# Turning the attention rows of the last batch two steps behind the scores

## The chip, the cores and the metric

The kernel runs on one core of one Trainium2 chip. The metric is the device time of one execution in microseconds (us); smaller is better. The five engines have their own instruction streams: TensorE (PE in the profile), VectorE (DVE), ScalarE (ACT), GpSimd (POOL) and SyncE (SP). They meet only at semaphores.

## The reference

Input `x` is (4, 256, 128), the context is (4, 256, 128). Everything is float32. The first half is cross attention with 16 heads of 8 columns, a causal mask and relative position scores; the second is a mixture of 8 experts of which each token takes two.

```python
q, k, v = heads(LN(x) @ Wq.T + bq), heads(ctx @ Wk.T + bk), heads(ctx @ Wv.T + bv)
attn = (q @ k.T + skew(q @ Er.T)) / sqrt(8)          # (4, 16, 256, 256), causal
x = x + softmax(attn) @ v
n = LN(x)
gate = softmax(n @ gate_w);  keep the two largest of 8, divide by their sum
h = relu(n @ W1[e] + b1[e])                          # 8 experts, 128 -> 256
x = x + sum over e of gate[e] * (h @ W2[e] + b2[e])
```

## The kernel before

The 1024 query rows are cut into 32 **blocks** of 32 rows (`BLOCKS`), 8 for each of the 4 batches; block n has the number k = n % 8 in its batch and looks at the first 32(k+1) keys. Four blocks make a **tile** of 128 rows, u = 0 to 7. A block holds all 16 heads of its rows in four groups of 8 rows, so that a score tile is 128 partitions (8 rows by 16 heads) by four groups by its keys.

The attention is one loop over n that every engine runs in its own stream. In step n

- PE does `scores(n)` (L821), which writes one of two score banks `sc[n % 2]` and so waits until block n - 2 has been exponentiated. It then does `values(u)` where `VALUES_AT` says so (the product of a finished tile's probabilities with v, into `tile_ps`), then `turn(m)` for each m in `TURN_AT[n]` (L872: transposes block m's rows through the banks `pt`, and waits until block m is exponentiated), and then the steps of `TILE_AT[n]` for the tiles behind (L911), all of which use the one bank `tile_ps`.
- DVE does `maxima(n)` (L1320), then `turned_out(m)` (copies the turned rows of the first 128 keys to `probsT`), then the steps of `TILE_AT[n]`, and in some steps the tables for the expert routing.
- ACT does `exponents(n)` (L1151): four groups, and between the second and the third, `values_out(u)` and `act_out(m)` (the turned rows of keys above 128). It may not write `probs[n % 3]` before block n - 3 is turned.

With `LAG = 1`, `TURN_AT[n]` is block n - 1. A block with k below 4 has one unit to turn, one with k of 4 or more has two, of up to four transposes each. Blocks 24 to 31 are the last batch. Their loop carries these steps for tile pair 2 (tiles 4 and 5): step 24 `VALUES_T` of tile 4, step 26 `values(5)`, step 28 `VALUES_T` of tile 5, step 29 `LN2_T` (transposes the rows that `norm2`, L1363, has normalised; it sits between the residual and the experts). `values(6)` stands in step 29, ahead of the turn and of `LN2_T`; the latter waits for ACT to have copied `values(6)` out of `tile_ps`. On DVE step 24 also holds `row_table`, step 27 `result_rows` and step 29 `pick`.

The residual of tile 5 on DVE ends with `var_eps` (L1360). POOL's stream waits for it in `power(2)` (L698), raises it to the power -0.5, and only then issues `load_slots` (L724): 15 indirect DMAs that gather the rows of the 15 expert slot tiles of batches 0 and 1, two to a pair, eight pairs. SP loads the weights of the same 15 slot tiles meanwhile (L644).

After the loop the streams are written out by hand. PE's begins: `turn_slots(0)`, `turn_slots(1)` (L945; a pair's rows transposed into `prep_ps`), `slot_hidden(0)`, `slot_hidden(1)`, `turn(31)`, the `GATE` step of pair 2, `VALUES_T` of tile 6, `turn_slots(2)`, `turn_slots(3)`, `values(7)`, `slot_expert(0)`, and then the other slot pairs and the 16 dense expert steps (8 experts for each of batches 2 and 3). `turn_slots(1)` waits for DVE's copy of pair 0 (`slots_out`, L1489), `turn_slots(3)` for the gathered rows of slot tiles 6 and 7.

Of the kernel before, what the change touches and what calls it, by code (L numbers as in the profile page):

```python
# [34 lines left out]
B, S, D, H, DH = 4, 256, 128, 16, 8  # L35
E, HID = 8, 256
P = 128
TILES = B * S // P
# [3 lines left out]
BLOCKS = B * S // BLOCK  # L42
PER_BATCH = S // BLOCK
# [80 lines left out]
LAST_BLOCK = [max(n for n in range(BLOCKS) if TILE_OF[n] == u) for u in range(TILES)]  # L124
# [22 lines left out]
LAG = 1  # L147
# [7 lines left out]

TURN_AT = {n: [n - LAG] if n >= LAG else [] for n in range(BLOCKS)}

UNITS_BEFORE = [0]  # L160
for _n in range(BLOCKS):
# [39 lines left out]


VALUES_AT = {LAST_BLOCK[_u] + 1 + LAG + _u % 2: _u for _u in range(TILES - 1)}
TILE_AT = [[] for n in range(BLOCKS)]
for _j in range(B - 1):
    TILE_AT[LAST_BLOCK[2 * _j] + 4 + LAG].append((_j, VALUES_T, 2 * _j))
# [15 lines left out]
def copied_count(b, step):  # L222

    return done_count(b, step) - len(ROWS_STEPS) * b
# [7 lines left out]
def tiles_before(j):  # L232

    return 2 * j + min(j, ROUTED)
# [7 lines left out]
def build(nc, t):  # L242
    ctx = ExitStack()
    with ctx:
# [168 lines left out]
        def value_step(b):  # L413

            return V_Q if b else KV
# [347 lines left out]
        def _(pe):  # L763
# [127 lines left out]
            def values(u):  # L891

                b, s = divmod(u, 2)
                last_unit = UNITS_BEFORE[LAST_BLOCK[u] + 1] - 1
                pe.wait_ge(turned_copied, copies_count(last_unit, False))
                if s:
                    pe.wait_ge(act_copied, copies_count(last_unit, True))
                if u == 0:
                    pe.wait_ge(filled, 3)
                else:  # L900
                    pe.wait_ge(pv_used, u)
                pe.wait_ge(prep_copied, copied_count(b, value_step(b)))
                for m in range(H // 4):
                    for c in range(s + 1):
                        for q in range(4):
                            mm = pe.matmul(tile_ps[VW * q:VW * (q + 1), P * m:P * (m + 1)],  # L906
                                           v_one[:, 2 * b + c, 4 * m + q, :], probsT[:, s + c, 4 * m + q, :],
                                           start=(c == 0), stop=(c == s), tile_position=(0, VW * q))
                mm.then_inc(pv_done, 1)

            def tile(j, step, u):  # L911
                last = JOBS[j][-1]
                if step == VALUES_T:
                    pe.wait_ge(pv_copied, u + 1)
                    if u % 2 == 0 and j:
                        pe.wait_ge(tile_copied, tiles_before(j))
                    for m in range(H // 4):
                        mm = pe.transpose(tile_ps[:, P * m:P * (m + 1)], pv_sb[:, u % 2, m, :], ident)  # L918
                elif step == LN2_T:
                    if j + 1 < B:  # L920
                        pe.wait_ge(pv_copied, last + 2)
                    pe.wait_ge(xn2_ready, j + 1)
                    for i, u in enumerate(JOBS[j]):
                        mm = pe.transpose(tile_ps[:, P * i:P * (i + 1)], xn2[:, u, :], ident)
                elif step == GATE:
                    pe.wait_ge(tile_copied, tiles_before(j) + 1)
                    pe.wait_ge(gate_loaded, 16)
                    for i in range(len(JOBS[j])):
                        mm = pe.matmul(tile_ps[:, E * i:E * (i + 1)], xn2T[:, j % 2, i, :], gate_sb[:, :],
                                       start=True, stop=True)  # L930
                elif step == COUNT:
                    pe.wait_ge(tile_copied, tiles_before(j) + 2)
                    pe.wait_ge(chosen_ready, j + 1)
                    width = len(JOBS[j]) * E
                    pe.matmul(tile_ps[:, 0:width], tri, member[:, JOBS[j][0]:last + 1, :].rearrange("p t e -> p (t e)"),
                              start=True, stop=False)
                    mm = pe.matmul(tile_ps[:, 0:width], ones,
                                   prior[:, JOBS[j][0]:last + 1, :].rearrange("p t e -> p (t e)"),
                                   start=False, stop=True)
                    if j == ROUTED - 1:  # L940
                        mm = pe.matmul(tile_ps[:, width:width + E], ones, prior[:, last + 1, :],
                                       start=True, stop=True)
                mm.then_inc(tile_done, 1)

            def turn_slots(p):  # L945

                w = len(pair_tiles(p))
                need = 16 * w
                pe.wait_ge(slots_loaded[p], need)
                if p == 0:  # L950
                    pe.wait_ge(rows_copied, 4 * B)
                elif p < 3:
                    pe.wait_ge(slots_copied, p)
                elif p == 3:
                    pe.wait_ge(exp_done, BLOCKS)
                else:
                    pe.wait_ge(slots_copied, p - 1)
                for s, i in enumerate(pair_tiles(p)):
                    mm = pe.transpose(slot_x_ps(p)[:, P * s:P * (s + 1)], slot_rows(i), ident)
                mm.then_inc(slots_turned, 1)  # L960

            def slot_hidden(p):

                pe.wait_ge(slots_copied, p + 1)
                pe.wait_ge(weights_loaded[p], 16 * len(pair_tiles(p)))
                if p < 2:
                    pe.wait_ge(exp_done, BLOCKS - 1)
                else:
                    pe.wait_ge(slot_relu_done, p - 1)
                for s, i in enumerate(pair_tiles(p)):  # L970
                    for c in range(2):
                        mm = pe.matmul(h_ps[p % 2][:, s, P * c:P * (c + 1)], weights(i)[:, P * c:P * (c + 1)],  # L972
                                       slots_T[:, p % 2, s, :], start=True, stop=True)
                mm.then_inc(slot_h_done, 1)
# [108 lines left out]
            j = B - 1  # L1083
            turn_slots(0)
            turn_slots(1)
            slot_hidden(0)
            slot_hidden(1)
            turn(BLOCKS - 1)
# [31 lines left out]
        def _(act):  # L1120
# [55 lines left out]
            def gate_exponents(j):  # L1176
                act.wait_ge(top_ready, j + 1)
                for u in JOBS[j]:
                    last = act.activation(gate_exp[:, u, :], logits[:, u, :], ACT.Exp, bias=neg_top[:, u:u + 1],
                                          accum_out=gate_sum[:, u:u + 1])  # L1180
                last.then_inc(gate_exp_ready, 1)

            def slot_relu(p):
                act.wait_ge(slot_h_done, p + 1)
                if p >= HT_BUFS:
                    act.wait_ge(slot_out_done, p - HT_BUFS + 1)
                for s, i in enumerate(pair_tiles(p)):
                    for c in range(2):
                        last = act.activation(hT[:, p % HT_BUFS, s, P * c:P * (c + 1)],
                                              h_ps[p % 2][:, s, P * c:P * (c + 1)], ACT.Relu,  # L1190
                                              bias=weights(i)[:, 2 * HID + c:2 * HID + c + 1])
                last.then_inc(slot_relu_done, 1)
# [30 lines left out]
            for n in range(BLOCKS):  # L1223
                exponents(n)
                if n == 0:
                    rows_out(0, 2)
                    rows_out(0, 3)
                    act.activation(probsT[:, 2, :, :].rearrange("p h q -> p (h q)"), nothing, ACT.Copy
                                   ).then_inc(probs_zeroed, 1)
                for b, step in PREP_AT[n]:  # L1230
                    if step in ROWS_STEPS:
                        rows_out(b, step - ROWS_0)
                for j, step, u in TILE_AT[n]:
                    if step == GATE:
                        gate_exponents(j)
            slot_relu(0)
            slot_relu(1)
            act_out(BLOCKS - 1)
# [13 lines left out]
        def _(dve):  # L1252
# [236 lines left out]
            def slots_out(p):  # L1489

                dve.wait_ge(slots_turned, p + 1)
                if p >= 2:
                    dve.wait_ge(slot_h_done, p - 1)
                w = len(pair_tiles(p))
                dve.tensor_copy(slots_T[:, p % 2, 0:w, :].rearrange("p s n -> p (s n)"), slot_x_ps(p)[:, 0:w * P]
                                ).then_inc(slots_copied, 1)
# [109 lines left out]
            j = B - 1  # L1606
            slots_out(0)
            slots_out(1)
            turned_out(BLOCKS - 1)
            tile_out(j - 1, GATE, None)  # L1610
            tile_out(j, VALUES_T, TILES - 2)
# [64 lines left out]
```

## Time and profile before

| | us |
|---|---|
| median of 3 runs | 172.69 |
| lowest, highest | 172.63, 172.89 |
| profiled execution, its own time | 173.58 |
| its span, first to last instruction | 171.4 |
| PE busy in the span | 153.3 (89%) |
| DVE, ACT, POOL busy | 118.3, 97.8, 74.9 |

The profile is of one execution. Times inside it are microseconds from its first instruction. A row of the timeline gives the start, the length and the instructions merged in it; what stands in brackets is how long the engine sat idle just before, and what it waited for. Neighbouring instructions overlap a little, so lengths are best taken from start to start.

### The profile page before, as it was taken

To read this page: it belongs to the slowest core of one execution; us is meant where nothing else is said; L and a number is where in the kernel's file an instruction comes from. 1 tells how busy PE (TensorE), PEld (TensorE's weight loads), DVE (VectorE), ACT (ScalarE), POOL (GpSimd) and SP (SyncE) were. 2 spreads that over 40 slices of the span, in tenths; PEclk is the share of its full clock that TensorE was granted. 3 is DMA by queue.
4 is the path that set the end of the run, shared out by engine and by line. 5 is a ranking of instruction groups with operands and counts; after the bars stand their busy time and mean duration, and the time that the engine had idled before them with its cause. 6 is when DMAs were issued, how large, how long until landed. Compare 5 with 4: busy or idle time off the path is not lost.

```text
span 171.4 us, 4790 instructions
## 1 busy us (share of the span) xinstructions
PE 153.3 (89%) x1754; PEld 128.2 (75%) x1755; DVE 118.3 (69%) x392; ACT 97.8 (57%) x266; POOL 74.9 (44%) x80
## 2 busy tenths in 40 slices
PE   6587796999999999999997897967999999999993
PEld 2256575778887788787776675666999999889992
DVE  2398974496977597968599978965389436635722
ACT  2383776895496794586793555275255435335350
POOL 8139599820365600455864405777610007720000
PEclk9999999999999999999999999999999999999999
DMA  5879999999793699995579648896132211211101
GB/s 115 262 150 237 227 196 224 198 233 197 239 310 54 37 261 254 245 205 80 28 191 232 167 93 237 281 297 190 46 82 61 62 51 31 61 31 33 53 11 31
DMA packets 34887, 25.68 MB, mean 150 GB/s; under 512 B 13648, under 2 KB 31040, under 8 KB 34736
## 3 DMA queue, kind: packets, MB, share of 16 engines
q1 hardware_dynamic: 32896, 22.49, 56.5%
q0 software_dynamic: 1376, 2.14, 6.4%
q10 hardware_dynamic: 592, 0.74, 1.6%
q8 instruction: 14, 0.23, 0.6%
q14 instruction: 9, 0.07, 0.1%
HBM read 11.59 MB, written 4.13 MB: 92 GB/s over the span
## 4 chain that ended last, share of the span: by engine, by line
PE 60%; DVE 18%; DMA 6%; issue 6%; POOL 5%; ACT 2%; ACTq 1%; DVEq 0%; POOLq 0%
PE sc L856 13%; PE pt L886 8%; PE sc L1041 8%; PE sc L1026 8%; DVE probsT L1344 4%; PE pt L986 4%; PE tile_ps L906 4%; POOL ctxT L727 4%; DMA ctxT<-slot_in,row_at 3%; DMA ctxT<-in_ctxT 3%; PE sc L972 3%; PE prep_ps L818 3%; DVE neg_max L1330 2%; POOL q_expand L678 1%; PE tile_ps L918 1%
## 5 line engine op out<-in xcount | busy, mean ns | idle before, releaser
L1167 ACT ACTIVATE probs<-sc,neg_max 128x32 f32<-128x32 f32 (+7 forms) x128 | 39.6, 378 | 29.8 <-DVE neg_max L1330 16.1
L856 PE MATMUL sc<-windows,q_mix 128*64 128x128 f32 (+7 forms) x512 | 41.1, 299 | 1.9 <-issue 1.3
L856 PEld LDWEIGHTS sc<-windows,q_mix 128*64 128x64 f32 x512 | 26.6, 137 | 10.0 <-issue 5.3
L1344 DVE COPY probsT<-pt 128x512 f32<-128x512 f32 (+3 forms) x48 | 24.4, 508 | 8.0 <-PE pt L886 7.1
L886 PE MATMUL pt<-wide,probs 128*128 128x128 f32 (+3 forms) x172 | 25.7, 282 | 3.3 <-ACT probs L1167 3.2
L678 POOL TENSOR_TENSOR q_expand<-q_sb,wide 128x512 f32<-128x512 f32 x14 | 15.4, 1122 | 28.0 <-DVE v_one L1289 22.2
L886 PEld LDWEIGHTS pt<-wide,probs 128*128 128x128 f32 (+3 forms) x172 | 17.8, 131 | 8.7 <-ACT probs L1167 4.5
L1204 ACT ACTIVATE hT<-sc,packed 128x256 f32<-128x256 f32 x32 | 13.4, 470 | 16.8 <-PE sc L1026 16.8
L1543 DVE SCALAR_TENSOR_TENSOR x<-sc,gates,x 128x128 f32<-128x128 f32 x32 | 9.7, 346 | 14.1 <-PE sc L1041 14.1
L1330 DVE TENSOR_REDUCE neg_max<-sc 128x4 f32<-128x128 f32 (+7 forms) x32 | 16.1, 502 | 2.2 <-PE sc L865 1.7
L1041 PEld LDWEIGHTS sc<-packed,hT 128*128 128x128 f32 x128 | 16.7, 191 | 1.0 <-ACT hT L1204 0.2
L1041 PE MATMUL sc<-packed,hT 128*128 128x128 f32 x128 | 17.0, 275 | 0.0
L1026 PE MATMUL sc<-xn2T,packed 128*128 128x256 f32 x64 | 16.7, 384 | 0.0
L1326 DVE TENSOR_REDUCE neg_max<-sc 128x2 f32<-128x256 f32 (+4 forms) x20 | 11.1, 553 | 5.9 <-PE sc L865 5.8
L758 POOL DMA_INDIRECT ctxT<-slot_out,result_at x8 | 7.7, 963 | 15.6 <-DMA slot_out<-xT 13.4
L865 PE MATMUL sc<-mask_bf 128*64 128x64 bf16 x128 | 12.9, 194 | 0.5 <-issue 0.5
L686 POOL TENSOR_TENSOR q_mix<-qT,wide 64x1024 f32<-64x1024 f32 x6 | 12.3, 2047 | 0.5
L906 PE MATMUL tile_ps<-probsT,v_one 128*32 128x128 f32 x384 | 12.1, 275 | 0.0
L1026 PEld LDWEIGHTS sc<-xn2T,packed 128*128 128x128 f32 x64 | 10.9, 191 | 1.1
L1149 ACT ACTIVATE probsT<-pt 32x512 f32<-32x512 f32 (+3 forms) x16 | 9.5, 592 | 3.9 <-PE pt L886 3.8
L698 POOL TENSOR_TENSOR rstd<-var_eps,minus_half 128x2 f32<-128x2 f32 x4 | 2.8, 711 | 18.3 <-DVE var_eps L1360 18.3
L906 PEld LDWEIGHTS tile_ps<-probsT,v_one 128*32 128x32 f32 x384 | 10.0, 110 | 1.1 <-issue 0.9
(187 smaller groups left out, 259.9 us busy)
## 6 DMA issues: line engine op xcount, KB each, us to landing
packed<-in_packed SPq DMA_DIRECT2D x4, 514.0 KB, 7.4
windows<-kT SPq DMA_DIRECT2D x8, 256.0 KB
slot_in<-zeros SPq DMA_DIRECT2D x1, 2048.0 KB, 9.4
q_mix<-in_packed SPq DMA_DIRECT2D x7, 257.0 KB, 3.3
windows<-kT SPq DMA_DIRECT2D x8, 224.0 KB
windows<-kT SPq DMA_DIRECT2D x8, 192.0 KB
windows<-in_er SPq DMA_DIRECT2D x2, 672.0 KB, 9.7
windows<-in_packed SPq DMA_DIRECT2D x5, 257.0 KB, 3.5
```

The source lines that it names most:

```text
L678: last = pool.tensor_tensor(*expand_operands(s, half), ALU.mult)
L686: pool.tensor_tensor(*heads_operands(b, s, half, 0, P // ROWS), ALU.mult).then_inc(heads_ready, 1)
L856: pe.matmul(sc[n % 2][HP * half:HP * (half + 1), g, 0:keys], q_mix[:, b % 2, half, s, group, :, :].rearrange("p h r -> p (h r)"), windows[ ...
L865: mm = pe.matmul(sc[n % 2][HP * half:HP * (half + 1), g - 1:g + 1, keys - BLOCK:keys], mask_bf[:, 0:HP], masks.rearrange("p (g c) -> p g c ...
L886: mm = pe.transpose(pt[unit % 2][0:m * keys, i * P:(i + 1) * P], probs[:, n % 3, m * i * pitch(n) + key0:m * i * pitch(n) + key0 + m * key ...
L906: mm = pe.matmul(tile_ps[VW * q:VW * (q + 1), P * m:P * (m + 1)], v_one[:, 2 * b + c, 4 * m + q, :], probsT[:, s + c, 4 * m + q, :], start ...
L1026: mm = pe.matmul(h_ps[i % 2][:, c, :], packed[:, e, P * c:P * (c + 1)], tok, start=True, stop=True)
L1041: mm = pe.matmul(o_ps[i % 2][:, s, :], hT[:, (i + PAIRS) % HT_BUFS, c, s * P:(s + 1) * P], packed[:, e, HID + D * c:HID + D * (c + 1)], st ...
L1167: last = act.activation(probs[:, n % 3, g * pitch(n):g * pitch(n) + keys], sc[n % 2][:, g, 0:keys], ACT.Exp, bias=neg_max[:, n % 4, g:g + 1])
L1204: last = act.activation(hT[:, (i + PAIRS) % HT_BUFS, c, :], h_ps[i % 2][:, c, :], ACT.Relu, bias=packed[:, e, 2 * HID + c:2 * HID + c + 1])
L1330: dve.tensor_reduce(neg_max[:, n % 4, g0:], sc[n % 2][:, g0:, 0:keys], AX.X, ALU.max, negate=True).then_inc(max_ready, 1)
L1344: last = dve.tensor_copy(out, src)
```

## The change

Four things. In the steps above 24 the loop turns block n - 2 and not n - 1, so that step 25 turns nothing and block 30 is left over; block 30 is turned in the part after the loop, behind `turn_slots(1)`, so that two blocks (30 and 31) are turned among the first slot tiles. `values(6)` moves from step 29 to step 30. `LN2_T` of pair 2 no longer waits for `values(6)`, and `values(6)` waits instead until DVE has copied the result of `LN2_T` out of `tile_ps`. ACT and DVE copy block 30 at the matching places of their streams.

```diff
-TURN_AT = {n: [n - LAG] if n >= LAG else [] for n in range(BLOCKS)}
+LAST = (B - 1) * PER_BATCH
+TURN_AT = {n: [n - LAG] if n >= LAG else [] for n in range(LAST + 1)}
+TURN_AT.update({n: [n - 2] if n > LAST + 1 else [] for n in range(LAST + 1, BLOCKS)})
@@
 VALUES_AT = {LAST_BLOCK[_u] + 1 + LAG + _u % 2: _u for _u in range(TILES - 1)}
+VALUES_AT[LAST_BLOCK[TILES - 2] + 3] = VALUES_AT.pop(LAST_BLOCK[TILES - 2] + 2)
@@ values(u), PE
                     pe.wait_ge(pv_used, u)
+                if u == TILES - 2:
+                    pe.wait_ge(tile_copied, tiles_before(B - 2) + 1)
@@ tile(j, step, u), PE
                 elif step == LN2_T:
-                    if j + 1 < B:
+                    if j + 2 < B:
                         pe.wait_ge(pv_copied, last + 2)
@@ after the loop, PE
             turn_slots(1)
+            turn(BLOCKS - 2)
             slot_hidden(0)
@@ after the loop, ACT
+            act_out(BLOCKS - 2)
             slot_relu(0)
@@ after the loop, DVE
             slots_out(1)
+            turned_out(BLOCKS - 2)
             turned_out(BLOCKS - 1)
```

## Rows read from the trace of the kernel before

**Rows 1.** The chain that ended last, 89 to 124 us: start, length, what.

```profile
103.96 0.18 DVE var_eps L1360
...
104.31 0.69 POOL rstd L698
...
105.19 1.03 POOL ctxT L727
...
114.05 5.30 DMA ctxT<-slot_in,row_at
```

**Rows 2.** Busy time by stretch: stretch and its length, PE, PEld, DVE, ACT, POOL, PEclk, DMA.

```profile
114.00:116.00 2.00, 1.78 (x16) 1.81 (x17) 0.50 (x2) 1.19 (x5) 1.65 (x2) 1.00 0.99 303
...
119.39:171.40 52.01, 48.69 (x403) 44.98 (x403) 28.21 (x119) 21.45 (x63) 11.86 (x13) 1.00 0.17 47
```

**Rows 3.** PE's timeline, 93 to 102 us (turn 24 to VALUES_T of tile 5).

```profile
93.33 0.33 PE L886 MATMUL pt<-wide,probs 128*128 128x128 f32 x1 [0.70 <-ACT probs L1167]
93.59 0.55 PE L856 MATMUL sc<-windows,q_mix 128*64 128x96 f32 x8
...
94.49 1.96 PE L906 MATMUL tile_ps<-probsT,v_one 128*32 128x128 f32 x64
96.55 0.44 PE L886 MATMUL pt<-wide,probs 128*128 128x128 f32 x2
...
98.81 0.64 PE L886 MATMUL pt<-wide,probs 128*96 128x128 f32 x4 [0.72 <-ACT probs L1167]
...
101.20 0.60 PE L918 MATMUL tile_ps<-wide,pv_sb 128*128 128x128 f32 x4
```

**Rows 4.** ACT's timeline, exponents of blocks 25 and 26.

```profile
95.57 0.93 ACT L1167 ACTIVATE probs<-sc,neg_max 128x64 f32<-128x64 f32 x4 [2.29 <-DVE neg_max L1330]
97.24 0.57 ACT L1167 ACTIVATE probs<-sc,neg_max 128x96 f32<-128x96 f32 x2 [0.74 <-DVE neg_max L1330]
```

**Rows 5.** DVE's timeline, 95 to 106 us (copies of blocks 24, 26, 27; residual 5; norm2).

```profile
95.45 1.17 DVE L1344 COPY probsT<-pt 32x128 f32<-32x128 f32 x4
96.65 0.56 DVE L1330 TENSOR_REDUCE neg_max<-sc 128x4 f32<-128x384 f32 x1
...
98.34 0.41 DVE L1330 TENSOR_REDUCE neg_max<-sc 128x2 f32<-128x256 f32 x1
99.49 0.69 DVE L1344 COPY probsT<-pt 96x512 f32<-96x512 f32 x1 [0.74 <-PE pt L886]
...
101.89 0.68 DVE L1344 COPY probsT<-pt 128x512 f32<-128x512 f32 x1
102.48 0.25 DVE L1351 RECIPROCAL inv_sum<-tile_ps 128x16 f32<-128x16 f32 x1
...
105.58 0.67 DVE L1366 TENSOR_SCALAR xn<-x,mean_var,rstd 128x128 f32<-128x128 f32 x2
```

**Rows 6.** PE's timeline, 103 to 120 us (values 6 to values 7).

```profile
103.27 1.08 PE L906 MATMUL tile_ps<-probsT,v_one 128*32 128x128 f32 x32
104.28 1.09 PE L886 MATMUL pt<-wide,probs 128*128 128x128 f32 x8
106.40 0.41 PE L924 MATMUL tile_ps<-wide,xn 128*128 128x128 f32 x2 [1.03 <-DVE xn L1366]
...
112.30 1.09 PE L886 MATMUL pt<-wide,probs 128*128 128x128 f32 x8 [0.75 <-ACT probs L1167]
113.23 0.38 PE L959 MATMUL prep_ps<-wide,ctxT 128*128 128x128 f32 x2
114.22 0.41 PE L959 MATMUL prep_ps<-wide,ctxT 128*128 128x128 f32 x2 [0.61 <-DVE slots_T L1495]
...
119.39 0.44 PE L959 MATMUL sc<-wide,ctxT 128*128 128x128 f32 x2 [0.55 <-DMA ctxT<-slot_in,row_at]
119.76 1.95 PE L906 MATMUL tile_ps<-probsT,v_one 128*32 128x128 f32 x64
```

**Rows 7.** The page's part 2: granted TensorE clock in 40 slices, tenths.

```profile
PEclk9999999999999999999999999999999999999999
```

## The prediction

> **What bounds the kernel now.** I read the chain that ended last first. Around the change it does not run over PE: it runs over DVE to `var_eps` at 103.96, over POOL's power at 104.31, over the first gather issue at 105.19, and from there over eight gather issues, one behind the other, to the DMA of slot tile 7, issued at 114.05 and landed 5.30 later [rows 1]. PE picks that up at 119.39 after 0.55 idle, in `turn_slots(3)`, and starts `values(7)` at 119.76 [rows 6]. From 119.39 to the end PE is busy 48.69 of 52.01 us [rows 2], so the rest is PE's own work in a fixed order, and I take it that what `values(7)` gains or loses is gained or lost at the end. The question is where `values(7)` goes.
>
> Then PE's timeline. Before it reaches 119.76 PE waits for ACT's exponents at a turn (0.70 at 93.33, 0.72 at 98.81 [rows 3], 0.75 at 112.30 [rows 6]), for DVE's normalised rows at `LN2_T` (1.03 at 106.40), for DVE's copy of slot pair 0 (0.61 at 114.22) and for the gather (0.55) [rows 6]. The change takes the first kind away. There are thus two bounds to move: the DVE, POOL, DMA chain, and PE's own order.
>
> **The DVE chain, steps 25 to 28.** Nothing differs ahead of step 25. There PE has no turn, so `scores(26)` is next; it waits for the exponents of block 24, which let PE go at 93.33. It starts then and not at 93.59: 0.26 earlier. `values(5)` moves from 94.49 to 94.23, and its end 1.96 later to 96.19. Turn 24, one transpose, 0.33 long, is done near 96.5 [rows 3]. On DVE the copies of block 24 used to run at 95.45 and the maxima of block 26 at 96.65 [rows 5]. Now the maxima stand first and run at 95.45, as their scores are done, and the four copies then wait for turn 24: 95.45 + 0.5 = 95.95 to 96.5, a new wait of 0.55. Two things go: the wait of 0.74 at 99.49 for turn 26 (from 98.34 + 0.34 to 99.49 it is 0.8 from start to start), because block 25's turned rows are there long before; and one copy between here and the residual of tile 5, since copy 27 (101.89 to 102.48, 0.59) falls to the step after [rows 5]. The tables of step 27 and the maxima move along unchanged. Sum: +0.55 - 0.80 - 0.59 = -0.84; with 0.74 in place of 0.80 it is -0.78. I take -0.80: the reciprocal at 102.48 goes to 101.68, `var_eps` from 103.96 to 103.16.
>
> This needs PE and ACT in time. The exponents of block 25 end at 95.57 + 0.93 = 96.50, those of block 26 can follow at once and not at 97.24 [rows 4]; in the trace PE got them 98.81 - 97.24 = 1.57 after that start, with the copy of `values(5)` in between, so `scores(28)` starts near 96.50 + 1.57 = 98.07. From turn 26 over `scores(28)` and turn 27 to `VALUES_T` of tile 5 it was 101.20 - 98.81 = 2.39 [rows 3]; now one turn is out of it, so `VALUES_T` is reached by 98.07 + 2.39 = 100.46 at the latest and done by 101.06, ahead of the 101.68 at which DVE wants it. The chain holds. If that slack of 0.6 were wrong, the step would fall back on PE. Bounds of the shift: -0.25 (only PE's 0.26 passes on, from 93.33 against 93.59) to -1.3 (no new wait).
>
> **PE from step 28 to `LN2_T`.** `LN2_T` waits for `norm2`, which waits for maxima 29, one copy, and POOL's power; all behind `var_eps`. So the two normalisations go from 105.58 [rows 5] to 104.78 and `LN2_T` from 106.40 [rows 6] to 105.60. PE meanwhile has less to do: `values(6)` (103.27 to 104.28, 1.01) is moved behind `LN2_T`, and of two turns before it one is pushed on [rows 6]. From `VALUES_T` of tile 5 to the end of `scores(29)` it was 103.27 - 101.20 = 2.07 [rows 3, 6]; reached near 100.05 to 100.46, PE has turn 27 behind it by 102.7 to 103.1 and then stands still until 105.60. The wait of 1.03 grows to 2.5 to 2.9. This is where most of the time won at the turns is given back: in a queue that goes in order, nothing behind `LN2_T` can fill the hole.
>
> **PE from `LN2_T` to `values(7)`.** Before: 119.76 - 106.40 = 13.36 [rows 6]. Added: `values(6)`, 1.01, and one turn more (28, 29, 30, 31 and not 29, 30, 31), 113.23 - 112.30 = 0.93. The wait of the moved `values(6)` for `LN2_T`'s copy costs nothing: `scores(30)` stands between them, and the copy is DVE's next work. Removed: 0.75 at the turn of block 30, which comes later than its exponents now, and the gather's 0.55, if the gather moves with POOL: 105.19 goes to 104.39, tile 7 from 119.35 to 118.55 [rows 1]. PE's own `turn_slots(3)` comes at 105.60 + 13.36 - 0.37 (119.39 to 119.76) + 1.01 + 0.93 - 0.75 - 0.55 = 119.23, after it. The wait of 0.61 at `turn_slots(1)` stays: DVE must copy block 29 and then pair 0, and I take 0.1 off, as that copy is already running when PE comes. Sum: 13.36 + 1.01 + 0.93 - 0.75 - 0.55 - 0.10 = 13.90. `values(7)`: 105.60 + 13.90 = 119.50, against 119.76: **-0.26**.
>
> In short the forecast is -0.80 of DVE's chain + 0.54 of PE's longer stretch. The ends: the added turn and `values(6)` are PE's own time and cannot be less than 1.8 (0.93 twice); the waits cannot give back more than 0.75 + 0.55 + 0.61 = 1.91; so the stretch grows by -0.1 to +1.2 (only 0.75 back).
>
> DVE's and ACT's added copies of block 30 stand among waits of theirs; the turn of block 30 comes before `slot_hidden(0)`, so ACT's relu starts no earlier, and PE asks for its result only after `values(7)`. SP's weight loads wait for nothing that moves later. The profiled execution took 173.58 with its span of 171.4, 0.89 above the median of 172.69; -0.26 makes it 173.3, and the median 172.43. I forecast 172.4.
>
> **A rule on the clock.** The granted clock is full in all 40 slices [rows 7], the 2.4 GHz level, and PE's longest hole in the rows here is 1.03; the change makes one of up to 2.9, the longest after the start. Were the clock to fall to 1.2 GHz there, matmuls behind it would take up to twice as long: over the 1.78 busy us of a 2 us stretch [rows 2] that is +1.8 for each such stretch, so from one to two of them +1.8 to +3.6, less what waits absorb; less 0.26, about 175. I give it 0.05, as the hole is bounded by work on both sides. The Trainium skill, "TensorE: Matmul & The Clock Gate", Part 1: The HAM clock gate, has the clock granted by activity and withdrawn after idleness, and its section on HAM oscillation shows a kernel whose waits between short bursts of matmuls throttle it each time. No row here has the lower level.
>
> **The rivals.**
> 1. *The hole at `LN2_T` decides* (the other side). PE gives up 1.94 of cover for it and gets it back only if `LN2_T` comes earlier. If DVE's chain moves less than 0.54, the kernel is slower: with -0.25 it is +0.29 (173.0), with no shift +0.54 (173.2). For it: DVE is the chain from 95.45 on, and it now waits for a turn placed behind 1.96 of `values(5)` [rows 3, 5]. Against: the 0.8 and the 0.59 are whole pieces. Chance 0.21, 172.8 to 173.3.
> 2. *The gather doesn't move.* The DMA engines are busy 0.99 at 114 to 116 [rows 2], with the weights; if slot tile 7 lands by the bytes ahead of it and not 5.30 after its issue, it stays at 119.35, `values(7)` at 119.76, and the time at 172.7. Against: it must stay put by over 0.4 before PE notices. Chance 0.10.
> 3. *More is won.* PE waits less in the tail than I leave it (0.51 for pair 0) or DVE's new wait of 0.55 is smaller, until the gather is again the bound: -0.80, so 171.9; anything from -0.4. Chance 0.19.
> 4. The clock, 175, chance 0.05.
>
> The forecast itself has 0.45, from 172.1 to 172.65. The range takes in rivals 2 and 3 and most of rival 1: 171.9 to 173.1. About 0.2% (0.35 us) is what a measurement of this kernel can tell from no change. Faster by more: 0.19 of the forecast's chance and 0.19 of rival 3, 0.38. Within: 0.26 of the forecast, rival 2, and 0.06 of rival 1, 0.42. Slower: 0.15 of rival 1 and the clock, 0.20.
>
> **What would show it.** In the changed profile: no wait for ACT at the turns of blocks 24 to 30; a wait of about half a microsecond on DVE ahead of block 24's copies near 96; `var_eps` near 103.2 and the first gather issue near 104.4 (right), or later than 104.9 (rival 1); a PE hole of 2.5 to 2.9 ahead of `LN2_T` at 105.6; no wait for the DMA at `turn_slots(3)` (there still: rival 2 or 3); `values(7)` at 119.5. It would be wrong as a whole if the stretch from `values(7)` to the end, 51.6 us, changed its length.

## The result: slower, 175.19 us against 172.66

| | before | changed |
|---|---|---|
| median, us | 172.66 (4 runs) | 175.19 (4 runs) |
| lowest, highest | 171.83, 172.89 | 174.26, 176.45 |
| profiled execution, its own time | 173.58 | 176.07 |
| its span | 171.4 | 173.9 |

The ratio is 1.0155, 95% interval [1.0106, 1.0204]. With twelve more executions it was 1.0083 [1.0042, 1.0123]. The ratios, here and below, leave out the executions that lie over 1.5% above the fastest of the same kernel. I had forecast 172.4 and a range of 171.9 to 173.1; the time lies outside.

The first profile of the changed kernel misleads about the cause, so it is read first. This is PE's timeline around the change (the marks of [rows 3] and [rows 6]); the changed kernel's line numbers are 3 to 7 higher.

```profile
92.93 1.09 PE L889 MATMUL pt<-wide,probs 128*128 128x128 f32 x8 [0.54 <-ACT probs L1173]
...
98.73 0.33 PE L889 MATMUL pt<-wide,probs 128*128 128x128 f32 x1
...
101.97 0.64 PE L889 MATMUL pt<-wide,probs 128*96 128x128 f32 x4
102.45 0.60 PE L923 MATMUL tile_ps<-wide,pv_sb 128*128 128x128 f32 x4
...
108.08 0.44 PE L929 MATMUL tile_ps<-wide,xn 128*128 128x128 f32 x2 [2.90 <-DVE xn L1373]
...
121.45 0.38 PE L964 MATMUL sc<-wide,ctxT 128*128 128x128 f32 x2
122.27 1.95 PE L911 MATMUL tile_ps<-probsT,v_one 128*32 128x128 f32 x64 [0.43 <-DVE attn L1359]
```

The waits for ACT at turns 24 to 30 are gone (one of 0.79 stands ahead of `scores(26)` at 95.95, where turn 24 used to wait 0.70), the wait ahead of `LN2_T` has grown from 1.03 to 2.90, the gather is no longer waited for at 121.45, and `values(7)` waits 0.43 for DVE, for the residual of tile 6. From turn 23 (92.93, before the first changed step) to `values(7)` it is 29.34 us. In the kernel before, turn 23 stands at 90.40 in the same view, and `values(7)` at 119.76 [rows 6]: 29.36. From `values(7)` to the end it is 51.63 against 51.64. So this profile shows no gain and no loss in what was changed; its 2.5 us are there by 92.93, in code that is the same in both. They come from the start. PE's timeline of the kernel before, and then of the changed one:

```profile
4.25 0.59 PE L1049 MATMUL sc<-zeros 128*128 128x512 bf16 x2
...
9.04 0.59 PE L1049 MATMUL sc<-zeros 128*128 128x512 bf16 x2
...
12.84 0.42 PE L856 MATMUL sc<-windows,q_mix 128*64 128x32 f32 x8 [0.60 <-ACT q_mix L1132]
```

```profile
4.39 1.06 PE L1054 MATMUL sc<-zeros 128*128 128x512 bf16 x2
...
9.75 1.06 PE L1054 MATMUL sc<-zeros 128*128 128x512 bf16 x2
...
15.27 0.43 PE L859 MATMUL sc<-windows,q_mix 128*64 128x32 f32 x8
```

The same pair of matmuls takes 1.06 us and not 0.59 until past 12 us, and the first scores start at 15.27 and not at 12.84: TensorE ran at its lower level there, although the page's clock line has full speed in every slice. Was this the change, or an accident of that execution, over another loss that this profile does not have? Two of the four executions, 174.26 and 174.31, had a mean granted clock of 0.99, which this one (1.00) had not.

### The profile page after: what moved, and what is told of

The parts are those of the page before. It is cut to its first block, busy times and chain, and to the rows that moved or that the text cites. A ratio compares the mean times of both kernels' runs of the same rounds, so it can differ in the third digit from the quotient of the medians.

```text
span 173.9 us, 4790 instructions
## 1 busy us (share of the span) xinstructions
PE 157.0 (90%) x1754; PEld 130.9 (75%) x1755; DVE 119.9 (69%) x392; ACT 98.2 (56%) x266; POOL 74.2 (43%) x80
## 4 chain that ended last, share of the span: by engine, by line
PE 70%; DVE 19%; ACT 4%; issue 3%; DMA 3%; SPq 0%; DVEq 0%
PE sc L859 15%; PE pt L889 10%; PE sc L1046 8%; PE sc L1031 8%; PE tile_ps L911 6%; DVE probsT L1351 4%; PE sc L977 4%; PE pt L991 4%; DMA wqkv<-in_wqkv 3%; PE prep_ps L821 3%; DVE q_mix L1324 2%; DVE neg_max L1337 2%; ACT probs L1173 2%; PE tile_ps L923 1%; DVE neg_max L1333 1%
## 5 line engine op out<-in xcount | busy, mean ns | idle before, releaser
L681 POOL TENSOR_TENSOR q_expand<-q_sb,wide 128x512 f32<-128x512 f32 x14 | 14.7, 1068 | 28.5 <-DVE v_one L1296 22.2
```

Source lines behind the costliest of these rows:

```text
L681: last = pool.tensor_tensor(*expand_operands(s, half), ALU.mult)
```

## The experiments

All times are medians of 12 executions (e15: 6) beside the kernel before on the same chip, its median 172.69 to 175.32 by chip and hour. Since the start of an execution adds up to 3 us to any kernel here, the two things to compare are the stretch from turn 23 to `values(7)` in the profile, and in how many executions the mean clock was 0.99 or lower. One recorded spell at the lower level takes 1.7 us of clock, 1% of 172: that is what 0.99 means.

### Both kernels again, and with a better start (e1 to e4)

e1 is the kernel before, e2 the changed one. e3 and e4 are the same two with

```diff
-WARM = (6, 2, 0, 2, 2, 0, 4, 4)
+WARM = (6, 5, 0, 2, 2, 0, 4, 4)
```

that is, with three more filling matmuls behind the first transposes.

> The kernel before, unchanged. Theory A (the 2.5 us of the first result lie in the start of the execution, where TensorE's matmuls ran at half rate until 14 us; it is a matter of the execution and not of the change): some executions of this kernel too come out 1.5 to 3.5 us above 172.7, and the profile of such a one shows the first 512-column matmuls after 4.2 us at 1.06 us a pair instead of 0.59. Theory B (it belongs to the changed program): all executions within 0.3 us of 172.7, ratio 1.000.

> The changed kernel again. Theory A: its executions fall in the same two or three levels as those of the kernel before, the fast ones at 172.4 to 172.9, and in a profile with a fast start the span is within 0.3 us of 171.4. Theory B: all executions at 174.2 to 176.5, none below 174. Either way the stretch from the turn of block 23 to values(7) is 29.3 to 29.4 us, as in the first profile of it (29.34) and as before the change (29.36).

> The kernel before with five instead of two filling matmuls behind the first transposes, where PE is idle 1.46 us for the weights. Theory A: more work there raises the clock sooner in more executions; slow starts become rarer, the fast level stays within 0.3 us of 172.7, or rises by up to 0.6 where the three more (0.22 us each at the full clock, 0.43 at half) end after the weights have landed. Theory B says nothing about it beyond 172.7 to 173.3.

> The changed kernel with the same three more filling matmuls. Theory A: the slow start goes or becomes rarer, median 172.4 to 173.2. Theory B (something else in the changed program costs 2 us before block 24): the slow start and 174.2 to 176.5 stay. The stretch from turn 23 to values(7) stays at 29.3 to 29.4 in both.

Measured: e1 172.61, e2 174.49 (ratio 1.0083), e3 173.53, e4 175.05 (ratio 1.0092 [1.0044, 1.0139]); clock of 0.99 or lower in 1, 9, 0 and 9 of 12, and in 7 of the 35 executions of the kernel before beside them. Theory A was right about the start: of those 35, 13 lie at 174.7 to 176.1. But it was not the whole: e4 was expected at 172.4 to 173.2. Theory B was right that the changed kernel is slower by something of its own: e3 against e4, both with the better start, is 0 against 9 of 12, and 1.5 us. And my expectation that the stretch would be 29.3 whatever the theory was wrong: it is 29.34 in e4's profile and 30.96 in e2's. PE's timeline of e4, then of e2:

```profile
105.09 0.44 PE L929 MATMUL tile_ps<-wide,xn 128*128 128x128 f32 x2 [2.87 <-DVE xn L1373]
105.45 0.98 PE L859 MATMUL sc<-windows,q_mix 128*64 128x224 f32 x8
```

```profile
104.56 0.44 PE L929 MATMUL tile_ps<-wide,xn 128*128 128x128 f32 x2 [2.86 <-DVE xn L1373]
104.93 1.58 PE L859 MATMUL sc<-windows,q_mix 128*64 128x224 f32 x8
```

Behind the same hole the same eight matmuls take 0.98 in one and 1.58 in the other. The stretches of e2 (the clock is the last but two column):

```profile
102.00:104.00 2.00, 0.00 (x0) 0.00 (x0) 1.97 (x6) 1.12 (x4) 1.27 (x2) 1.00 0.81 224
104.00:105.00 1.00, 0.44 (x4) 0.27 (x6) 0.51 (x2) 0.23 (x1) 0.69 (x2) 1.00 0.85 236
105.00:106.00 1.00, 1.00 (x8) 0.70 (x10) 0.93 (x11) 0.00 (x0) 0.75 (x1) 0.58 0.91 228
106.00:107.00 1.00, 1.00 (x10) 0.69 (x8) 0.90 (x6) 0.00 (x0) 0.94 (x1) 0.50 0.92 269
107.00:108.00 1.00, 1.00 (x8) 0.44 (x5) 0.93 (x7) 0.00 (x0) 0.70 (x2) 0.50 0.80 275
108.00:109.00 1.00, 1.00 (x31) 0.88 (x31) 0.99 (x2) 0.50 (x2) 0.70 (x2) 0.71 1.13 325
```

PE is idle to 104.56; under a microsecond after it has begun again the granted clock goes to 0.50, the 1.2 GHz level, stays there for three us of full PE work, and comes back. The stretch is 1.62 longer (30.96 - 29.34). In the times, the executions with 0.99 and those with 1.00 have medians 1.3 apart in e2 and 2.3 in e4, with only three at 1.00 in each. This is the fourth rival of the prediction.

### The hole filled, halved, and moved (e5 to e8)

e5 puts empty work into the hole:

```diff
+                if n == NORM_N:
+                    pe.wait_ge(exp_done, n)
+                    keep_clock(11)
                 for j, step, u in TILE_AT[n]:
                     tile(j, step, u)
```

`NORM_N` is 29, the step of `LN2_T`; `keep_clock(11)` issues eleven matmuls of 512 columns on zeros.

e6 puts `scores(30)` into it: PE skips `LN2_T` in step 29 and does it in step 30.

```diff
                 scores(n)
+                if n == NORM_N + 1:
+                    tile(B - 2, LN2_T, None)
...
                 for j, step, u in TILE_AT[n]:
-                    tile(j, step, u)
+                    if n != NORM_N:
+                        tile(j, step, u)
```

e7 is the kernel before with only `values(6)` moved to step 30 and its two waits, e8 the kernel before with e6's edit.

> The changed kernel with 11 filling matmuls on zeros, 512 columns each (about 0.22 us), ahead of LN2_T of pair 2, in the hole of 2.9 us. Theory C (in most executions TensorE's clock falls to 1.2 GHz behind this hole, for some 3 us, at 1.6 us lost): executions with a mean clock of 0.99 go; the median comes down by 1.3 to 2 us against the changed kernel, to within 0.5 us of the kernel before; ratio 0.998 to 1.004. LN2_T itself stays where it was, so that turn 23 to values(7) is 29.3 in every execution. Rival D (the loss is in the order of the tail, behind LN2_T, and the clock goes with it by chance): no change against the changed kernel, 1.008 stays.

> The changed kernel with LN2_T of pair 2 behind scores(30) and not ahead of it: real work, 1.75 us, fills the hole. Theory C: the hole shrinks to about 1.1 us, the clock stays, and PE reaches values(7) up to 1.75 us earlier as far as PE's own order bounds it; the gather of slot tile 7 then bounds it, which landed 0.8 us earlier than before the change. values(7) 28.5 to 28.9 after turn 23, not 29.3; time 0.4 to 0.8 us below the kernel before, ratio 0.995 to 0.998. Rival D: also the clock would stay low in some executions, ratio about 1.004.

> The kernel before with one part of the change alone: values(6) behind LN2_T, in step 30, with its two waits; the turns as before. LN2_T is reached 1.0 us earlier, waits until the same time, so the hole is 2.0 us and not 1.0, and the moved 1.0 us comes behind it. If a hole of 2 us is enough, executions with a clock of 0.99 appear and the median is 1.5 to 2.5 us above the kernel before (ratio 1.010 or more); if not, only the 1.0 us shows, less the 0.55 of the wait for the gather and what ACT's wait at turn 30 gives up: 0 to 0.5 us slower, ratio 1.000 to 1.003.

> The kernel before with LN2_T of pair 2 behind scores(30): its hole of 1.03 us is filled with scores. PE is then 1.0 us ahead, but the gather, which hangs on POOL's power and not on LN2_T, lands when it did, at 119.35 in the first trace, and turn_slots(3) waits for it. So theory (the gather is the other bound): 0 to 0.2 us faster, wait at turn_slots(3) 1.0 to 1.5 us. If PE's order were the bound alone: 1.0 us faster, ratio 0.994.

Measured: e5 175.31, ratio 1.0084 [1.0032, 1.0135]; e6 175.98, 1.0082 [1.002, 1.0144]; e7 175.40, 1.0031 [0.9966, 1.0095]; e8 178.10, 1.0131 [1.0051, 1.0212]; the kernel before beside them 175.32. Clock of 0.99 or lower in 5, 9, 8 and 12 of 12, in the kernel before in 7 of 35. On this chip more than half of the executions of the kernel before itself were above 175, and by times alone e5 and e6 are misses: neither came down. Their profiles did what was expected: 29.36 in e5 and 28.61 in e6, both without a fall in the middle (e6's clock fell at 8 to 11 us, in the start). So the times of this set tell little, and e9 and e10 repeat the two with the quiet start.

e7 shows that a 2 us hole can do it, though its ratio is not the 1.010 that was expected of that case; its interval takes in 1. PE's timeline and the stretches:

```profile
108.70 0.44 PE L927 MATMUL tile_ps<-wide,xn 128*128 128x128 f32 x2 [1.95 <-DVE xn L1369]
```

```profile
107.00:109.00 2.00, 0.30 (x2) 0.20 (x2) 1.64 (x4) 1.80 (x5) 1.50 (x3) 1.00 0.83 231
109.00:111.00 2.00, 2.00 (x18) 1.44 (x18) 1.69 (x15) 0.00 (x0) 1.70 (x2) 0.71 0.80 253
111.00:113.00 2.00, 2.00 (x34) 1.41 (x34) 1.93 (x8) 0.37 (x2) 1.39 (x3) 0.50 0.88 284
```

e8 was expected to gain and made the worst hole of the set. PE's timeline, DVE's timeline, and the stretch behind:

```profile
106.78 0.44 PE L925 MATMUL tile_ps<-wide,xn 128*128 128x128 f32 x2
...
112.77 1.09 PE L887 MATMUL pt<-wide,probs 128*128 128x128 f32 x8 [2.72 <-ACT probs L1171]
```

```profile
107.25 0.42 DVE L1380 COPY xn2T<-tile_ps 128x256 f32<-128x256 f32 x1 [1.28 <-PE tile_ps L925]
...
110.15 0.61 DVE L1330 TENSOR_REDUCE neg_max<-sc 128x2 f32<-128x448 f32 x1
```

```profile
116.00:120.00 4.00, 3.73 (x25) 3.64 (x23) 0.89 (x3) 2.59 (x9) 2.83 (x3) 0.72 0.57 193
```

Here PE comes to `LN2_T` without a wait, but later than the normalised rows are there. DVE waits for it, 1.28 us; its next work (`pick`, then the maxima of block 30 at 110.15) shifts, ACT's exponents behind these, and PE waits 2.72 at the turn of block 30. The clock then falls in the middle of slot pairs 0 and 1. I had asked only what PE gains and what the gather bounds, not who stands behind `LN2_T`'s copy in DVE's queue.

### The same with a quiet start (e9 to e12)

e9, e10, e11 are e5, e6, e7 with `WARM[1]` at 5; e12 is e3 once more.

> The changed kernel with five filling matmuls at the start (as the fourth kernel) and the 11 in the hole ahead of LN2_T. With five at the start the kernel before had no mean clock under 0.997 in 12 executions, the changed one 0.99 in 9 of 12. Theory C (the 0.99 of the changed kernel is the fall behind the 2.9 us hole): with the hole filled 0 to 2 of 12 at 0.99; median equal to the kernel before with the same start, within 0.3 us. Rival D (the tail's order): 0.99 in most executions, median 1.5 to 2 us above.

> The changed kernel with five filling matmuls at the start and LN2_T behind scores(30). The holes are 1.1 and 0.7 us, with 0.4 us of matmuls between. Theory C: clock 1.00 in at least 10 of 12; turn 23 to values(7) 28.6 us; median 0.6 to 0.8 us below the kernel before with the same start. If two holes so near each other act as one of 1.8, clocks of 0.99 come up in several executions and the median is no better than the kernel before.

> The kernel before with five filling matmuls at the start and values(6) behind LN2_T alone: a hole of 1.95 us. Theory C with a graded chance: the clock falls in fewer executions than behind 2.9 us (9 of 12) but in more than behind 1.0 us (0 of 12), 3 to 7 of 12. Turn 23 to values(7) without a fall 29.2, with it 30.85 as in the first profile of it. Time of the executions without a fall: within 0.3 us of the kernel before with the same start.

> The kernel before with five filling matmuls at the start, once more, as the kernel to compare the three with on this chip. Theory C and what the third kernel showed: no execution with a clock of 0.99 from a fall in the middle; 172.7 to 174.2; late starts (about 3 us more, or 1.7 with a clock of 0.99) rare against the kernel before.

| | base | hole ahead of `LN2_T` | median | clock 0.99 or lower | turn 23 to `values(7)` |
|---|---|---|---|---|---|
| e12 | before | 1.03 | 173.40 | 0 of 12 | 29.11 |
| e3 (other chip) | before | 1.02 | 173.53 | 0 of 12 | 29.10 |
| e11 | before, `values(6)` moved | 1.94 | 174.11 | 2 of 12 | 30.84 (with a fall) |
| e4 (other chip) | changed | 2.87 | 175.05 | 9 of 12 | 29.34 (without) |
| e9 | changed, filled with zeros | 0.53 | 173.38 | 0 of 12 | 29.40 |
| e10 | changed, filled with `scores(30)` | 1.15, then 0.72 | 172.55 | 2 of 12 | 28.59 |

e9 is the test of the cause. Its PE timeline:

```profile
103.01 2.54 PE L1055 MATMUL sc<-zeros 128*128 128x512 bf16 x11
106.07 0.44 PE L930 MATMUL tile_ps<-wide,xn 128*128 128x128 f32 x2 [0.53 <-DVE xn L1377]
...
120.33 1.95 PE L912 MATMUL tile_ps<-probsT,v_one 128*32 128x128 f32 x64 [0.44 <-DVE attn L1363]
```

With eleven matmuls that compute nothing, before an instruction that waits anyway, no execution has a 0.99, and the changed kernel is at the time of the kernel before with the same start, 173.38 against 173.40. The order of the tail, rival D, is the same in e9 and e4; in the stretch it costs at most 0.3 (29.40 against 29.11). One thing is missing: the changed kernel with the hole open was not run on this chip, so that the step from 9 of 12 to none is between two chips. What needs no such comparison are the profiles: behind the open hole two of the four of the changed kernel have the fall (e2, and e15 below), with it filled neither of two (e5, e9). e11 is a half miss: 2 of 12 where 3 to 7 were expected, and its executions without a fall still have a median near 173.8, 0.4 above e12. e10 takes 0.85 off e12's time, where 0.6 to 0.8 was expected; the stretch shows 0.52 of it (28.59 against 29.11). Against the kernel before with its own start neither gains on this chip: the ratio is 1.0045 [1.002, 1.007] for e9 and 1.0007 [0.998, 1.0035] for e10.

### Both small holes filled, and the count on one more chip (e13 to e15)

e13 is e6 with filling matmuls into a bank that is free there, around the moved `LN2_T`; e14 is e6 again, e15 the changed kernel again.

```diff
                 if n == NORM_N + 1:
+                    pe.wait_ge(rows_copied, 4 * B)
+                    fill(4)
                     tile(B - 2, LN2_T, None)
+                    fill(2)
```

> The changed kernel with LN2_T behind scores(30) and 4 filling matmuls ahead of it and 2 behind it, in the holes of 1.1 and 0.7 us that are left there; the start as in the kernels before and after the change. Theory C: no fall in the middle, turn 23 to values(7) 28.6 us, so 0.7 us below the kernel before: median of the undisturbed executions 171.7 to 172.2, ratio 0.995 to 0.998. If the gain of 0.7 is paid back by something behind values(7), the stretch from there to the end grows from 51.6 us and the ratio is 1.000.

> The same without the filling matmuls, once more (its first 12 executions, on another chip, had a mean clock of 0.99 in 9, with the five filling matmuls at the start it was 2 of 12). If two holes of 1.1 and 0.7 us, 0.4 us apart, let the clock fall: 0.99 in half of the executions or more, median 1 to 1.7 us above the kernel with them filled. If the first 0.99s were of late starts: as few here as in the kernel before, and median equal to the filled one.

> The changed kernel, a third time, beside the two. Theory C: mean clock 0.99 or lower in 7 to 11 of 12, those 1.5 to 1.8 us above the ones at 1.00 that started alike; ratio 1.006 to 1.012 against the kernel before; turn 23 to values(7) 29.3 or 30.9.

Measured: e13 ratio 0.9937 [0.9879, 0.9995], five of its 12 executions between 171.6 and 172.75 (172.41 in the middle, where 171.7 to 172.2 was expected), clock of 0.99 or lower in 3; e14 1.0000 [0.9949, 1.005], 5 of 12; e15 1.0101 [0.9998, 1.0204], 6 of 6; the kernel before beside them 5 of 23. Over all 12 executions e13's median, 173.96, is not below that of the kernel before (173.62), since 6 of its 12 and 10 of the other's 23 lie above 174.2. So: 0.3 to 0.5% by the stretch (28.58 against 29.1 to 29.4), 0.6% by the ratio, whose interval nearly reaches 1, and no cure for the start. That e13 beats the kernel before over all its executions is not shown. PE's timeline of e13, then of e14:

```profile
105.17 0.44 PE L930 MATMUL tile_ps<-wide,xn 128*128 128x128 f32 x2 [0.18 <-DVE xn L1385]
105.44 0.59 PE L1061 MATMUL prep_ps<-zeros 128*128 128x512 bf16 x2
106.33 1.08 PE L912 MATMUL tile_ps<-probsT,v_one 128*32 128x128 f32 x32 [0.29 <-DVE xn2T L1395]
...
118.61 1.95 PE L912 MATMUL tile_ps<-probsT,v_one 128*32 128x128 f32 x64 [0.23 <-DVE attn L1371]
```

```profile
108.14 0.44 PE L930 MATMUL tile_ps<-wide,xn 128*128 128x128 f32 x2 [1.08 <-DVE xn L1377]
109.30 1.75 PE L912 MATMUL tile_ps<-probsT,v_one 128*32 128x128 f32 x32 [0.72 <-DVE xn2T L1387]
```

Turn 23 at 90.03 in e13 makes 28.58 to `values(7)`; the 0.7 is not paid back, the rest is 51.69. In e14 the clock fell behind the two holes of 1.08 and 0.72 (the same 32 matmuls take 1.75 and not 1.08, and the stretch is 29.94), where in the profiles of e6 and e10, with the same two holes, it did not.

## Why the prediction was wrong

By its own steps, from turn 23 at 0 in both profiles:

- **DVE's chain, -0.80.** Right. `var_eps` went from 13.56 to 12.80, -0.76. DVE's timeline of the changed kernel has the new wait of 0.57 (0.55 was worked out) and no wait ahead of copy 26:

```profile
99.10 1.18 DVE L1351 COPY probsT<-pt 32x128 f32<-32x128 f32 x4 [0.57 <-PE pt L889]
...
103.66 0.68 DVE L1351 COPY probsT<-pt 96x512 f32<-96x512 f32 x1
104.25 0.24 DVE L1358 RECIPROCAL inv_sum<-tile_ps 128x16 f32<-128x16 f32 x1
```

- **The hole at `LN2_T`, 2.5 to 2.9.** Right: 2.90. `LN2_T` came 0.85 earlier.
- **PE from `LN2_T` to `values(7)`, +0.54.** A miss in size: 13.36 [rows 6] became 14.19, +0.83. The part up to `turn_slots(3)` grew less than worked out, 12.99 to 13.37; but `values(7)` then waits 0.43 for DVE's residual of tile 6, which no term of my sum had. Before the change the wait for the gather covered that residual; I asked what is late next and looked only at PE and the gather. PE's timeline shows it from `VALUES_T` of tile 6 on, in the kernel before, in e3 (the kernel before, in an execution where PE did not wait for the gather) and in the changed kernel:

```profile
118.00 0.63 PE L918 MATMUL tile_ps<-wide,pv_sb 128*128 128x128 f32 x4 [0.36 <-DVE logits L1379]
```

```profile
118.16 0.63 PE L918 MATMUL tile_ps<-wide,pv_sb 128*128 128x128 f32 x4 [0.36 <-DVE logits L1379]
...
119.66 1.95 PE L906 MATMUL tile_ps<-probsT,v_one 128*32 128x128 f32 x64 [0.28 <-DVE attn L1352]
```

```profile
120.77 0.63 PE L923 MATMUL tile_ps<-wide,pv_sb 128*128 128x128 f32 x4 [0.36 <-DVE logits L1386]
```

  Up to there the stretch grew by 1.09 (11.60 to 12.69), just the 1.01 + 0.93 - 0.75 - 0.10 of my sum, although the wait for pair 0 stayed at 0.61. From there to `values(7)` it is 1.76 before and 1.50 in the other two: without the gather there were 0.26 to win and not 0.55. That is the term that was mis-sized. With it the local gain is nothing: -0.85 + 0.83 = -0.02, not -0.26. The profiles of the kernel before and of e1, e3 and e12 spread from 29.10 to 29.36, those of the changed order without a fall (the first, e4, e5, e9) from 29.34 to 29.40, so 0 to 0.3 slower is as good a reading.
- **The gather, rival 2.** Fell: no wait for the DMA is left at `turn_slots(3)`. The DMA of slot tile 7 is issued at 115.83, 22.90 behind turn 23 and not 23.65, and takes 3.5 in this profile and not 5.30, so it lands 2.55 earlier; my sum had kept the 5.30. Its length varies with the execution: 4.7 in e3, where PE did not wait for it either.
- **Rival 1.** Its mechanism was not what cost: `LN2_T` came 0.85 earlier, beyond its point of 0.54 (0.83, as the stretch really grew).
- **The clock, rival 4, chance 0.05.** This is the step that failed: "I give it 0.05, as the hole is bounded by work on both sides". The hole was foreseen to a tenth, its consequence priced at +1.8 to +3.6 and the time put near 175. That the median is 175.19 is in part luck, since it holds late starts too. Measured, one fall costs 1.62 (30.96 - 29.34), just under the low end. What was wrong was the chance: work on both sides did not protect; e2's PE was at work up to the hole (1.70 of the 2 us from 100 to 102) and fully after it. A mean clock of 0.99 or lower came in 3 of 4, 9 of 12 and 6 of 6 executions of the changed kernel. I took the full clock line [rows 7] as a sign of safety, and it could not be one: in that profile no hole in the neighbourhood was longer than 1.03, so it said nothing about 2.9. The range left the one rival out whose price was largest.
- **The Trainium skill**, "TensorE: Matmul & The Clock Gate", section on HAM oscillation, shows waits for DMA between short bursts of matmuls that throttle a kernel each time around its loop. The trace of e2 agrees in kind: a fall behind a wait of 2.86. I set the case of the Trainium skill below a row that did not bear on it. The waits in it are of some 3 to 5 us and longer than any here, and here it was not each time: behind the same 2.9 us two profiles (the first one and e4) have no fall.

Part of the first 2.5 us was never the change: a late start took the first execution to 176.07 by its profile, and probably another to 176.45. What the change itself costs is about 0.8 to 1.0% (e2, e4, e15; the interval of e15 just takes in 1), most of it the clock.

It stays open why the clock falls behind a given hole in one execution and not in the next, and why e6 and e14 have so many executions at 0.99 (9 and 5 of 12) where e10 has 2, and e7 has 8 where e11 has 2; e6's own fall was in the start, so its count does not say how many lay in the middle. e10 and e11 differ from e6 and e7 in the start and in the chip, and no run separates the two.

## What to carry to other kernels

Gathering several small waits of TensorE into one long one can lose even where the sum of the waits is no larger: weigh the longest hole and not only the total, and count a full clock in the old profile as evidence only up to the longest hole that it contains, and not for two holes close together (e14). Before moving covered work behind a waiting instruction, look for work that can stand ahead of it (here the next block's scores, 0.7 us), and ask whose queue waits for the moved instruction's result. And a single profile may have its difference in another place than the median: measure both kernels from marks ahead of and behind the change.

## What the runs showed of the hardware

- The clock goes down after the work has begun again, not in the hole: PE began at 104.56 in e2, and the clock of the microsecond from 105 was 0.58; in e8 it began at 112.77, and the microsecond from 113 was still at 1.00 and the one from 114 (with a further wait of 0.61 in it) at 0.91, before 0.50. Every recorded fall lost 1.7 us of clock, whether behind 1.95 us (e7, e11), 2.72 (e8), 2.73 (e15), 2.86 (e2) or 1.08 and 0.72 (e14). In time it was 1.62 in e2 and 1.35 in e14 (29.94 against 28.59 in e10).
- No profile with a longest hole of 1.03 there (before, e1, e3, e12), or with it filled (e5, e9, e13), has a fall in the middle. The length of the hole alone does not decide: 1.08 and 0.72 close together had one once in three profiles, 2.9 had none in two.
- A start at the lower level can be missing from the record: the first profile of the changed kernel has a granted clock of 1.00 throughout, and matmul pairs at 1.06 instead of 0.59 until past 12 us. It costs 2.4 us at the first scores. e7, whose start is that of the kernel before, has it in its profile (first scores at 15.71), so it does not come from the change; executions of the kernel before of 175.6 to 176.1 at a clock of 1.00 are probably the same.
- With three more filling matmuls in the idle time for the first weights, 2 of the 60 executions of e3, e9, e10, e11 and e12 are above 174.4, both e11's with a clock of 0.99 or lower, where the kernel before beside them had 22 of 70. In e4 the late starts cannot be told from the falls by the times. It is no free gain: e3 and e12 stood at ratios of 1.0025 [0.9992, 1.0058] and 1.0028 [0.9996, 1.0061].
